# A four-slot exp ring and no unread weight loads in a fused attention and feed-forward layer

**Profiler page.** The page is one execution under the profiler, slowest core; times in us unless marked ns, Lnnn a source line. Parts: engine busy times, 40 slices in busy tenths (PEclk is TensorE's granted clock), DMA queues, the critical chain, the costliest instruction groups (busy, mean ns, idle before and its releaser), DMA issues.

```text
span 6248.6 us, 62057 instructions; the slowest of 8 cores (6169.3 to 6248.6 us)
## 1 busy us (share of the span) xinstructions
PE 4798.0 (77%) x20400; PEld 1849.1 (30%) x20400; DVE 1849.1 (30%) x2803; ACT 1176.4 (19%) x1301; POOL 440.5 (7%) x811
## 2 busy tenths in 40 slices
PE   0988994556446777775599999788849999978894
PEld 0333331111101111111244444233314444433331
DVE  0222221444242222222444454100044454430004
ACT  0000001666207777760000000000000000000000
POOL 0000000000000000000000000122200000012220
PEclk9999997877768888887799999899969999999986
DMA  9233245011511100124255555688834555558883
GB/s 152 50 62 60 50 84 146 29 31 33 134 62 53 39 31 31 38 41 141 41 97 98 95 97 94 128 175 170 177 89 89 95 98 98 95 102 183 188 181 95
DMA packets 361120, 586.15 MB, mean 94 GB/s; under 512 B 86192, under 2 KB 209264, under 8 KB 357744
## 3 DMA queue, kind: packets, MB, share of 16 engines
q0 software_dynamic: 157488, 260.75, 27.5%
q1 hardware_dynamic: 203328, 321.43, 16.8%
HBM read 754.48 MB, written 88.28 MB: 135 GB/s over the span
## 4 chain that ended last, share of the span: by engine, by line
PE 52%; DMA 17%; ACT 11%; DVE 11%; issue 5%; another core or an unknown queue 2%; DVEq 0%; ACTq 0%; SPq 0%; POOLq 0%; POOL 0%
PE ps L733 14%; PE ps L743 14%; ACT ar L551 9%; PE ps L860 9%; DMA ar<-wd 8%; DMA vspill<-ar 4%; PE ps L343 4%; DMA ar<-wospill 3%; DVE ar L564 2%; PE ps L586 2%; PE ps L436 2%; PE ps L528 1%; PE ps L373 1%; PE ps L659 1%
## 5 line engine op out<-in xcount | busy, mean ns | idle before, releaser
L733 PE MATMUL ps<-ar 128*128 128x512 bf16 x4096 | 1220.8, 380 | 61.1 <-DMA ar<-wg 32.4
L743 PE MATMUL ps<-ar 128*128 128x512 bf16 x4096 | 1220.4, 380 | 1.0 <-DMA ar<-wu 1.0
L860 PE MATMUL ps<-ar 128*128 128x512 bf16 x4096 | 980.4, 398 | 209.4 <-DMA ar<-wd 135.5
L551 ACT ACTIVATE ar<-ps 128x1024 bf16<-128x1024 f32 x960 | 918.8, 1051 | 288.9 <-PE ps L536 243.7
L586 PE MATMUL ps<-ar 128*65 128x512 bf16 x1920 | 630.4, 412 | 216.7 <-DVE ar L564 211.2
L860 PEld LDWEIGHTS ps<-ar 128*128 128x128 bf16 x4096 | 403.7, 101 | 786.1 <-issue 449.1
L564 DVE TENSOR_TENSOR ar<-ar 128x512 bf16<-128x512 bf16 x768 | 325.6, 425 | 901.6 <-ACT ar L551 857.5
L733 PEld LDWEIGHTS ps<-ar 128*128 128x128 bf16 x4096 | 401.1, 98 | 547.2 <-issue 65.6
L743 PEld LDWEIGHTS ps<-ar 128*128 128x128 bf16 x4096 | 401.2, 98 | 486.4 <-issue 4.5
L528 PE MATMUL ps<-ar 64*128 64x512 bf16 x960 | 389.3, 411 | 145.3 <-DMA ar<-qspill 113.6
L763 ACT ACTIVATE ar<-ps 128x1024 bf16<-128x1024 f32 x128 | 131.1, 1024 | 1609.0 <-PE ps L733 965.8
(11 more groups left out here) (103 smaller groups left out, 2593.4 us busy)
## 6 DMA issues: line engine op xcount, KB each, us to landing
ar<-hspill SPq DMA_DIRECT2D x512, 256.0 KB, 4.8
ar<-wg POOLq DMA_DIRECT2D x128, 512.0 KB, 6.5
ar<-wu POOLq DMA_DIRECT2D x128, 512.0 KB, 8.8
ar<-wd POOLq DMA_DIRECT2D x512, 128.0 KB, 5.2
ar<-wospill SPq DMA_DIRECT2D x96, 512.0 KB, 3.8
hspill<-ar SPq DMA_DIRECT2D x128, 256.0 KB, 6.7
ar<-xT POOLq DMA_DIRECT2D x8, 2048.0 KB, 18.1
ar<-xTo POOLq DMA_DIRECT2D x8, 2048.0 KB, 15.8
```

The costliest lines, as they stand in the source:

```text
L551: lambda e, b0=b0, eap=eap: e.activation(eap, ps[:, b0 * 512:(b0 + 2) * 512], AF.Exp, scale=0.125),
L733: lambda e, bb=bb, th=th, kc=kc, s=s, wgs=wgs: e.matmul(bank(bb + th), wgs[:, kc * 128:(kc + 1) * 128], x1[:, kc * 2048 + s * 512: kc * 20 ...
L743: lambda e, bb=bb, th=th, kc=kc, s=s, wus=wus: e.matmul(bank(bb + 2 + th), wus[:, kc * 128:(kc + 1) * 128], x1[:, kc * 2048 + s * 512: kc ...
L860: lambda e, bi=bi, ft=ft, th=th, ic=ic, wst=wst, hst=hst: e.matmul(bank(bi), wst[:, ft * 128:(ft + 1) * 128], hst[:, th * 512:(th + 1) * 512],
```

**Starting point.**

| what | before |
|---|---|
| time, two executions | 6206.83 and 6552.77 us, median 6379.8 us |
| the profiled execution's own time | 6250.19 us |
| its span on the slowest core (core 5) | 6248.6 us |
| spans of the eight cores | 6169.3 to 6248.6 us |
| TensorE matmul busy | 4798.0 us (77%) |
| VectorE busy | 1849.1 us (30%) |
| ScalarE busy | 1176.4 us (19%) |
| chain that ended last: TensorE, DMA, ScalarE, VectorE | 52%, 17%, 11%, 11% |
| chain: loads of the W_O copy | 3% |
| mean granted TensorE clock, core 5 | 0.891 |

**Reference program.**

```python
IN_OFF, OUT_OFF = [0, 256, 1024, 2048], [0, 256, 768, 1536]   # 4 + 8 + 12 heads of 64
Q_all, K_all, V_all = x @ W_Q, x @ W_K, x @ W_V
# per tier: K and V also get a rank-8 correction from the later inputs (tiers 0 and 1)
scores = jnp.einsum('bhqd,bhkd->bhqk', Qh, Kh) / jnp.sqrt(jnp.float32(dk))
scores = jnp.where(causal, scores, jnp.float32(-1e+30))
attn = jax.nn.softmax(scores, axis=-1)
out = jnp.einsum('bhqk,bhkd->bhqd', attn, Vh)
x = layernorm(x + concatenate(head_outs) @ W_O)
h = silu(x @ w_gate) * (x @ w_up)            # 2048 -> 8192
h_sparse = _sparsify_2to4(h)                 # the 2 largest of every 4 stay
x = layernorm(x + h_sparse @ w_down)
```

**Change tried.** The exp ring of the attention stage gets a fourth slot, at the columns where the normalisation buffer lay; that buffer, and the two temporaries of the first layernorm, move to columns 86144 and up. The loop over head pairs in the output projection ends at the largest number that a block of the group uses: 6 in groups 0 and 1, 12 in groups 2 and 3.

```diff
-        e=[Buf(), Buf()], e3=[Buf(), Buf(), Buf()], efin=Buf(),
+        e=[Buf(), Buf()], e3=[Buf() for _ in range(4)], efin=Buf(),
...
-                er = erot[0] % 3
+                er = erot[0] % 4
                 erot[0] += 1
                 eB = B["e3"][er]
                 eap = A(e_o + er * 1024, 1024)
...
         for grp4 in range(4):
             fms = list(range(4 * grp4, 4 * grp4 + 4))
-            for ho in range(HPN):
+            nho_g = max((2 if fm < 2 else (6 if fm < 8 else HPN)) for fm in fms)
+            for ho in range(nho_g):
                 rsl = ho % 2
                 rB = B["ring"][rsl]
                 wst = A(ring_o + 4096 + rsl * 2048, 2048)
...
-                     tmpA=lambda i: A(e_o + 3072 + i * 512, 512),
+                     tmpA=lambda i: A(86144 + 1024 + i * 512, 512),
                      tmpB=B["efin"])
...
 def _finalize_hp(kb, B, A, bank, kb_cnt, c, hp, e_o, sm32, rowb, onesr,
                  AFv, ALUv):
-    fo = e_o + 3072
+    fo = 86144
```

**Predicted.** Unread weight loads in the output projection were taken to lie on the path that sets the end: 6229 us less 54, attention counted zero, gives 6175 us, 8 in 10 between 6125 and 6265 us.

**Outcome.** Run time went down by 0.76%.

The changed kernel is faster by 0.76%: the ratio of its time to that of the kernel before is 0.9924, 95% interval 0.9899 to 0.9949. On some 6230 us that is 47 us, with an interval of 32 to 63 us. Its profiled execution took 6185.55 us, with spans of 6116.0 to 6184.0 us on the eight cores.

The account below looks back on a forecast made before the run.

Parts of the forecast that it names:

- The forecast of 54 us from the projections: Output projection, both passes: unread weight loads go, taking an estimated 13.5 us off each of four TensorE gaps, 54 us in all.
- VectorE's additions: Output projection, ahead of the third group: eight additions that free the banks were expected to remain in the gap; no separate size.
- the fourth slot counts zero, with a ceiling of 34.6 us in its favour: Attention: the old slot never held an exp up, so the larger ring gains zero, at most 34.6 us.
- The 34.6 us of idle time booked to the masking multiplies: Attention: ScalarE's exps wait for masking multiplies 34.6 us in all, taken as the most the larger ring could gain.
- The clock was named as the danger: Feed-forward: denser work might lower TensorE's clock 3%, costing 100 us, time about 6275 us; no chance of its own given.

**Why the prediction was right in its range and wrong in one step.**

**The main cause.** The kernel became faster because the output projection no longer loads weights that nobody reads. Before, its first two groups of output blocks passed six 512 KB loads each without a matmul, and in the two passes together TensorE stood still 14 to 16 us at each of four places. With the shorter loops alone the two projection stages fell from 141.1 and 138.6 us to 114.1 and 113.3 us, and attention did not move (547.3 us against 547.0 us, 905.7 us against 906.0 us). In the changed kernel the two projections are 52.8 us shorter. About a third of it, 18.6 us, is given back in attention, by the ring of four slots: its exps carry their waits in another order, and TensorE's clock stays low for longer (0.73 against 0.81 of full speed in the first attention stage of core 0).

**The forecast of 54 us from the projections** measured 52.8 us. Its reasoning held: in each gap one load wait stays, and three further steps of the two-slot weight ring, of about 4.5 us each, go. Ahead of the third group VectorE's additions became the limit, as was said.

**The step that failed: the fourth slot counts zero, with a ceiling of 34.6 us in its favour.** The prediction counted the fourth slot as worth nothing, since by program order the old slot never held an exp up. Program order was read rightly: the waits for the slot stand behind the wait for the scores on ScalarE's queue, and in 1197 of 1200 cases on core 0 they passed within 0.1 us each, so there was no gain to be had. That it could cost was not considered, and it cost 18.6 us. With the ring and the moved buffer alone the first attention stage went from 547.0 to 560.6 us and the second from 906.0 to 910.6 us; with three slots and the moved buffer it was back at 547.5 and 904.8 us.

The cost goes through TensorE's clock, 0.81 before and 0.73 after in the first stage of core 0. Three things show it. ScalarE and VectorE were busy as long as before, and only the matmuls took longer, 340.35 us against 314.58 us. A pair of heads takes 45 to 46 us at a mean clock of 0.80 and 47 to 48 us at 0.68, with either ring. And with 14 matmuls of no use in each wait for the normalisation, which held the clock at 0.89, the stage with four slots fell to 542.0 us. What sets it off are the waits: with four slots but each exp waiting as in a ring of three, the stage took 549.0 us. Each wait is an instruction of its own, and one more of them delays the exp by 0.055 us; with four slots they stand at other exps than with three.

The 34.6 us of idle time booked to the masking multiplies (32.0 us on core 0) were no ceiling either, as these waits had been met before. On core 0 they fell to 7.8 us while the time booked to scores rose from 1347.6 to 1371.7 us, and with four slots and the older waits they were back at 35.4 to 38.5 us: the booking goes with the wait instruction.

**The clock was named as the danger, at the wrong place.** The prediction feared a lower clock in the feed-forward stage from denser work. There it was 0.95 in both on most cores, and the stage took 3146.3 and 3141.4 us (the over 3400 us named in the prediction are busy times of matmuls that overlap). It fell in attention, where TensorE is busy only 58% of the time (314.58 of 546.50 us) and stands idle for over 4 us twice for each pair of heads, while the two chains are normalised.

The Trainium skill, page "TensorE: Matmul & The Clock Gate", section "HAM oscillation — how this bites in real kernels", describes short bursts of matmuls between waits after which every burst starts at half rate. By that rule a low stretch for each pair of heads is to be expected, and the trace agrees: some 18 us of it in each of 45 to 46 us before the change, and on core 0 the clock fell during the first idle stretch of over 4 us in ten of eleven cases. The 12 us more of the long kind are another matter: there the clock fell some 11 us ahead of that stretch, with no such stretch earlier in the pair. The Trainium skill, page "Perfetto Trace Analysis", section "Identifying Dependency Chains", notes that an instruction that waits on several engines may have separate semaphore instructions put ahead of it. The trace agrees that they are separate: ScalarE's queue has one of 17 ns for each semaphore, written by the kernel itself, and the next follows after 0.055 us.

**What stays open.** Which fine shift in time keeps the clock down. In the eighth pair of heads of core 0 the fourth, fifth and sixth exp began 4.17, 5.65 and 7.24 us after the first with three slots, and 4.04, 5.68 and 7.14 us with four: shifts of at most 0.13 us. The first of them is about the length (0.11 us) of the two ring waits that the fourth exp no longer carries. That these small shifts decide between 18 and 30 us at the low clock is an inference; the runs show only that the waits do. With the useless matmuls and three slots the first stage took 537.1 us, 4.9 us less than with four; the clock was 0.03 higher, and the two were not split further. Of the 14 us, 2 stay with four slots and the older waits.

**The net** is thus -52.8 + 18.6 = -34.2 us in the stages that the change touches, inside the timed 32 to 63 us. The predicted 6175 us lies close to 0.9924 of 6230 us, 6183 us, and that is partly luck: with attention's 18.6 us counted, the forecast of 54 us would have been some 35 us, and the time 6194 us. Of the timed 47 us, some 13 lie outside the stages that the change touches, or in the noise.

**What to carry to other kernels.**

Before giving a ring another slot, read in program order whether the old slot's release ever came last; if it did not, there is nothing to gain, and the slot changes which instructions carry waits, which here cost 18.6 us. Where TensorE alternates between short work and waits of several us, price a change by the granted clock of each repetition, not by waits alone: here identical work fell into repetitions of 45 to 46 and of 47 to 48 us. Idle time booked to one of several semaphores is no bound on a gain. A loop that issues loads should end where its last reader ends.

**What was unexpected of the hardware.**

The clock of TensorE took one of two courses for each pair of heads, mostly some 18 or some 30 us at the lower level (1.2 of 2.4 GHz), with the same instructions on TensorE in attention. Which one depended on what ScalarE's exps wait for: the long course came 7 times in 264 with three slots, 101 times in 176 with four, and 5 times in 44 with four slots and the waits of three. 336 more matmuls in a pass of 12 head pairs made the first attention stage 19 us shorter (561.1 to 542.0 us) by holding the clock at 0.89, though a single pair of heads gains only about 1 us from 0.80 to 0.92 and about 2 us from 0.68 to 0.80.
